# Two attentions' fixed order: keys' copies in three steps, next group's preparation a unit earlier, outputs turned last, queries copied by ScalarE in the second

## The chip, the cores and the metric

The kernel runs on one core of one Trainium2 chip. The metric is the device time in microseconds, and less is better. TensorE (PE; its weight load is PEld), VectorE (DVE), ScalarE (ACT), GpSimd (POOL) and SyncE (SP, which issues the DMAs) each take their own list of instructions in order, and wait for each other on semaphores.

## The reference

Sixteen sequences of 128 tokens with 128 channels pass through four layers: two attentions across to a context, each followed by a feed-forward part. All is FP32.

```python
x = x + xattn0(layernorm(x), ctx)      # 16 heads of 8
x = x + ffn(layernorm(x))              # 384 hidden, weights dequantized
x = x + xattn1(layernorm(x), ctx)      # biases, layernorm of each head of q and k, rope on q
x = x + moe(layernorm(x))              # 16 experts, gated q, k, v, causal attention

def xattn0(x, ctx):                    # xattn1 normalizes and rotates the heads first
    q, k, v = heads(x @ Wq.T), heads(ctx @ Wk.T), heads(ctx @ Wv.T)
    att = softmax(q @ k.T / sqrt(8))
    return merge(att @ v) @ Wo.T
```

## The kernel before, in words

The order is written out by hand. The sixteen samples are four groups of four (`GROUP = 4`). In an attention a sample has four units, each of four heads, so a group has 16 (`UNITS`). `core` runs over n = 0 to 15, and each engine goes through the same `core` with its own steps; the groups 1 and 2 are one body that is looped over, group 0 and 3 stand outside. L0 is the first attention, L1 the second, and the four layers run one after another.

At n of a group g:

- TensorE does the scores of unit n + 6 (L707: queries QT against KD, the keys in a block-diagonal spread over four heads). VectorE takes the negated maximum of each row from PSUM (L1287, `negm`).
- TensorE does the transposed scores of unit n (L718 adds the maximum, L720 multiplies KT, the keys, with QD, the spread queries). ScalarE takes the exponential into P (L997).
- At every second n, TensorE multiplies P with V for two units (L735).
- At n = 2, 6, 10, 14 a sample's output is turned (L744, `step_o`); one unit later it is normalized by VectorE (ON) and turned back (L749, `step_on`; ScalarE copies it to OT, L1008); one more and it is projected (L753, `step_out`); then VectorE adds it to X (L1313, `step_add`). OS is the copy of the output out of PSUM (ScalarE, L1004).
- VectorE turns a sample's maxima in `step_mt` (L1296) two units ahead of the sample's first.

Beside it, a group prepares the next one. Its steps hang at fixed n in the table `WHEN`, one set for each attention, and a time of 16 or more is n - 16 of the next group: `stats` (L1147), `var` and `xh` normalize the tokens (GpSimd takes the power, `rstd`, L553); `xt` turns them on TensorE (L650), ScalarE copies them to XT (L949; the tile is ATT in the second attention); `project` makes q, k and v of a sample (L679, L680) into bank 6 or 7; in the first attention ScalarE and VectorE then split q and k into high and low parts (`hi`, L942, and `lo`, L1181). In the second attention a longer chain lies between: bias on VectorE (L1211), squares on GpSimd (L578), sums on VectorE (L1216), a logarithm and an exponential on ScalarE (L964, L966), a Newton step (L1225 to L1228), scaling (L1245) and rotation (L1250 to L1264) on VectorE, for sample 0 by itself and for samples 1 to 3 together (`rest1`, `rest2`), the keys' scale and shift on GpSimd (L585, L588), and the split last.

`turn` transposes a sample's split q into bank 6 and its k into bank 7 (L692, eight products). `move1` copies q to QT on VectorE (L1197, `q_sb`) and two of four slices of k to KD on ScalarE (L979, L980). `move2` copies the other two (L983, L984) and all of k to KT (L985), and only then gives `k_sb`:

```python
def move2(s):
    nc.scalar.copy(*k_block(s, 2))
    nc.scalar.copy(*k_block(s, 3))
    nc.scalar.copy(KT[:, s].rearrange("p t k -> p (t k)"), bank[SIDE[1]][:]).then_inc(L.k_sb, 1)
```

Both banks have to be free for the next `turn`. SP spreads QT to QD by four DMAs a sample when `q_sb` is given. The steps of the output stand ahead of the side steps of the same n on every engine. On GpSimd the power of group g + 1 stands behind the fourth V move of group g, which waits for P·V of the group before.

## Time and profile before

| | us |
|---|---|
| median of three runs | 583.61 |
| lowest, highest | 581.51, 585.3 |
| profiled execution, its time | 585.62 |
| its span | 583.8 |
| mean granted clock of TensorE, share of full speed | 0.904 |

The busy shares of the span are 76% for TensorE, 73% for VectorE, 54% for ScalarE and 25% for GpSimd. The first attention runs from about 8 to 184 us, the feed-forward part to 232, the second attention to 416, the experts to the end. The lines of the profile are those of the kernel before. A row of the timeline is start, duration, engine, line, operation, output <- inputs, count, and in brackets the idle time ahead of it with what ended it. A row of waits is: who <- for whom, total, times, longest. The durations are of one profiled execution.

### The profile page before, as it was taken

What the parts mean: (1) busy time and instruction counts of PE and PEld (TensorE: products, weight loads), DVE (VectorE), ACT (ScalarE), POOL (GpSimd) and SP (SyncE); (2) the same over time, 40 slices, a digit from 0 to 9 for tenths busy, and PEclk for the clock granted to TensorE, in tenths of its full rate; (3) what the DMA queues carried; (4) which work ended last, traced back from release to release, by engine and by line L of the source; (5) the groups of instructions that cost most, each with busy time, mean ns of one, the idle gap of its engine ahead of it and who ended that gap; (6) DMA issues with size and microseconds to landing.
All of it is one profiled execution on the core that took longest, in us unless ns stands there. A gap on an engine that the chain in (4) does not pass through costs nothing.

```text
span 583.8 us, 10390 instructions
## 1 busy us (share of the span) xinstructions
PE 445.9 (76%) x3466; PEld 349.0 (60%) x3466; DVE 424.7 (73%) x1150; ACT 313.2 (54%) x725; POOL 144.4 (25%) x135
## 2 busy tenths in 40 slices
PE   1678887778667876594985886788677888999787
PEld 1445665556445755363664664565576777788676
DVE  7386665765885887878778778777478898884644
ACT  1477775866933213664664664775444716528230
POOL 5100100100522031333033023010262643534600
PEclk9789988998978989687797797899879999999898
DMA  7511101210100000111011010010000000000000
GB/s 202 175 38 38 37 19 46 42 41 18 37 19 1 2 10 10 37 24 31 19 38 37 19 37 18 18 37 20 1 1 0 1 1 20 1 1 19 2 14 23
DMA packets 24523, 16.80 MB, mean 29 GB/s; under 512 B 4129, under 2 KB 22177, under 8 KB 24353
## 3 DMA queue, kind: packets, MB, share of 16 engines
q1 hardware_dynamic: 24480, 16.26, 11.0%
q8 instruction: 23, 0.38, 0.3%
q14 instruction: 20, 0.16, 0.1%
HBM read 6.82 MB, written 1.05 MB: 13 GB/s over the span
## 4 chain that ended last, share of the span: by engine, by line
PE 34%; DVE 33%; issue 18%; ACT 9%; POOL 4%; DVEq 0%; POOLq 0%; ACTq 0%
PE bank L692 4%; PE bank L892 4%; DVE negm L1287 3%; DVE XH L1170 3%; PE bank L707 2%; PE bank L836 2%; PE bank L735 2%; PE bank L720 2%; DVE QK L1181 2%; DVE TH L1583 2%; PE bank L837 2%; PE bank L838 2%; PE bank L718 2%; DVE MT L1296 1%; DVE wide L1467 1%
## 5 line engine op out<-in xcount | busy, mean ns | idle before, releaser
L1287 DVE TENSOR_REDUCE negm<-bank 128x4 bf16<-128x512 f32 x128 | 86.9, 687 | 31.3 <-PE bank L707 30.1
L997 ACT ACTIVATE P<-bank 128x512 f32<-128x512 f32 x128 | 76.5, 601 | 44.6 <-PE bank L720 44.4
L707 PE MATMUL bank<-KD,QT 128*128 128x512 f32 x128 | 69.3, 547 | 27.9 <-DVE QT L1197 11.4
L720 PE MATMUL bank<-QD,KT 128*128 128x512 f32 x128 | 64.9, 507 | 0.0
L692 PE MATMUL bank<-ident,QK 128*128 128x128 f32 x256 | 45.1, 335 | 15.5 <-ACT KT L985 5.4
L718 PE MATMUL bank<-MT,sel 128*128 128x128 bf16 x512 | 54.2, 232 | 0.0
L836 PE MATMUL bank<-wqkv_hi,QK 128*128 128x384 f32 x128 | 49.1, 383 | 3.3 <-DVE wide L1465 2.9
L692 PEld LDWEIGHTS bank<-ident,QK 128*128 128x128 f32 x256 | 38.2, 176 | 19.8 <-issue 13.3
L707 PEld LDWEIGHTS bank<-KD,QT 128*128 128x128 f32 x128 | 27.8, 221 | 35.9 <-issue 17.2
L718 PEld LDWEIGHTS bank<-MT,sel 128*128 128x128 bf16 x512 | 31.9, 104 | 23.4 <-issue 18.5
L837 PE MATMUL bank<-wqkv_lo,QK 128*128 128x384 f32 x128 | 45.4, 355 | 0.0
L838 PE MATMUL bank<-wqkv_hi,QK 128*128 128x384 f32 x128 | 45.2, 353 | 0.0
L553 POOL TENSOR_TENSOR rstd<-vpe,mhalf 128x4 f32<-128x4 f32 x16 | 16.2, 1013 | 111.2 <-DVE vpe L1164 111.1
L735 PE MATMUL bank<-P,V 128*32 128x128 f32 x1024 | 42.6, 286 | 0.0
L892 PE MATMUL bank<-wmo,TH 128*128 128x128 f32 x256 | 36.7, 294 | 4.9 <-DVE TH L1583 4.9
L892 PEld LDWEIGHTS bank<-wmo,TH 128*128 128x128 f32 x256 | 35.3, 208 | 7.5 <-issue 4.8
L1467 DVE SCALAR_TENSOR_TENSOR wide<-bank,RW,wide 128x192 f32<-128x192 f32 x80 | 28.6, 411 | 13.5 <-PE bank L838 12.1
L1074 ACT ACTIVATE P<-bank,RW 128x192 f32<-128x192 f32 x64 | 22.3, 433 | 26.1 <-PE bank L838 26.0
L735 PEld LDWEIGHTS bank<-P,V 128*32 128x32 f32 x1024 | 24.9, 112 | 16.6 <-issue 15.5
L979 ACT CAST KD<-bank 32x512 fp32r<-32x512 f32 x32 | 18.3, 573 | 30.1 <-PE bank L692 30.1
L563 POOL TENSOR_TENSOR V<-VR,ones 128x128 f32<-128x128 f32 x16 | 7.3, 456 | 108.7 <-PE bank L735 101.6
L1583 DVE TENSOR_TENSOR TH<-ATT,bank 128x512 f32<-128x512 f32 x32 | 21.6, 684 | 11.4 <-PE bank L892 5.9
(197 smaller groups left out, 1058.7 us busy)
## 6 DMA issues: line engine op xcount, KB each, us to landing
QD<-QT SPq DMA_DIRECT2D x128, 64.0 KB, 2.0
CT<-ctx_dram SPq DMA_DIRECT2D x8, 256.0 KB, 3.2
wide<-wqkv_dram SPq DMA_DIRECT2D x1, 1536.0 KB, 6.5
X<-x_dram SPq DMA_DIRECT2D x4, 256.0 KB, 5.2
out_dram<-X SPq DMA_DIRECT2D x4, 256.0 KB, 2.0
wmo<-wmo_dram SPq DMA_DIRECT2D x1, 512.0 KB, 6.9
wkv<-wkv_dram SPq DMA_DIRECT2D x2, 128.0 KB, 3.4
HT<-wg_dram SPq DMA_DIRECT2D x1, 192.0 KB, 5.4
```

The source lines that it names most:

```text
L692: i = nc.tensor.transpose(bank[SIDE[w]][:, t * S:(t + 1) * S], QK4[:, s, w, 4 * t:4 * t + 4].rearrange("p h a d -> p (h a d)"), ident[:])
L707: nc.tensor.matmul(bank[S_BANK[n % 2]][:], QT[:, s, t, :], KD[:, s % 2, t].rearrange("p j k -> p (j k)"), start=True, stop=True).then_inc( ...
L718: nc.tensor.matmul(dst[:, j * S:(j + 1) * S], sel[:, 4 * t + j, :], MT[:, s, :], start=(j == 0), stop=False, skip_group_check=True)
L720: nc.tensor.matmul(dst[:], KT[:, s, t, :], QD[:, s % 2, t].rearrange("p j q -> p (j q)"), start=False, stop=True, skip_group_check=True).t ...
L735: i = nc.tensor.matmul(bank[O_BANK][32 * j:32 * j + 32, t * S:(t + 1) * S], V[:, s, 4 * t + j, :], P[:, n % PRING, j * S:(j + 1) * S], sta ...
L836: nc.tensor.matmul(dst, hi, w_hi, start=True, stop=False)
L837: nc.tensor.matmul(dst, hi, w_lo, start=False, stop=False)
L838: nc.tensor.matmul(dst, lo, w_hi, start=False, stop=True).then_inc(M.y_ps, 1)
L892: i = nc.tensor.matmul(bank[OUT_BANK][:, s * C:(s + 1) * C], MX[:, c % 2, s * S:(s + 1) * S], wmo[:, c, :], start=(c == 0 and s == 0), sto ...
L997: nc.scalar.activation(P[:, n % PRING, :], bank[ST_BANK[n % 2]][:], ACT.Exp, scale=SCORE_SCALE)\
L1287: V_.tensor_reduce(negm[:, s, 4 * t:4 * t + 4], bank[S_BANK[n % 2]][:].rearrange("p (j k) -> p j k", j=4), AX, ALU.max, negate=True).then_ ...
L1467: last = V_.scalar_tensor_tensor(acc, y, w, acc, ALU.mult, ALU.add)
```

## The change

It has five parts. (1) The keys' copies are in three steps: `move1` two slices of KD, `move2` the other two and `k_sb`, `move3` KT with a semaphore of its own, `kt_sb`. Scores wait for `k_sb`; the transposed scores, the next `turn` and the next projection into bank 7 wait for `kt_sb`. (2) The preparation is up to one unit earlier in both tables. (3) TensorE, alone of the engines that run `core`, takes the side steps ahead of the output's steps of the same n. (4) In the second attention ScalarE copies q to QT (`move_q`), and VectorE no longer does. (5) On GpSimd the power of the next group stands ahead of the fourth V move of this one.

```diff
@@ core @@
-                if of(through):
+                if of(through) and not side_first:
                     group, unit = of(through)
                     (step_o, step_on, step_out, step_add)[phase](group, unit // TILES)
                 for step, *which in side.get(n, ()):
                     step(*which)
-        WHEN = ({"stats": 0, "var": 0, "xh": 1, "xt": 3, "project": (3, 4, 5, 6), "lo": (3, 4, 5, 7),
-                 "turn": (7, 10, 14, 17), "move1": (7, 11, 14, 17), "move2": (8, 12, 15, 18)},
-                {"stats": 0, "var": 0, "xh": 1, "xt": 2, "project": (3, 4, 4, 5), "sum": (3, 4, 4, 5), "newton": 6,
-                 "scale_k": 6, "scale_q": 6, "rope1": 6, "rope2": 6, "hi": (6, 9, 10, 12), "lo": (6, 9, 11, 13), "rest1": 7,
-                 "rest2": 7, "turn": (8, 10, 13, 16), "move1": (8, 11, 14, 17), "move2": (8, 11, 14, 18)})
+                if of(through) and side_first:
+                    group, unit = of(through)
+                    (step_o, step_on, step_out, step_add)[phase](group, unit // TILES)
+        WHEN = ({"stats": 0, "var": 0, "xh": 1, "xt": 2, "project": (2, 3, 4, 5), "lo": (2, 3, 4, 5),
+                 "turn": (6, 10, 14, 17), "move1": (6, 10, 14, 17), "move2": (7, 11, 15, 18), "move3": (8, 12, 16, 18)},
+                {"stats": 0, "var": 0, "xh": 1, "xt": 2, "project": (2, 3, 3, 4), "sum": (3, 3, 4, 4), "newton": 5,
+                 "scale_k": 5, "scale_q": 5, "rope1": 5, "rope2": 5, "hi": (5, 8, 10, 12), "lo": (5, 9, 11, 13), "rest1": 6,
+                 "rest2": 7, "turn": (6, 10, 13, 16), "move_q": (6, 10, 13, 16), "move1": (6, 10, 13, 16), "move2": (7, 11, 14, 17), "move3": (8, 12, 15, 17)})
@@ gpsimd @@
                 for s in range(GROUP):
+                    if s == GROUP - 1 and more:
+                        token_rstd(L, g + 1)
                     pool.wait_ge(L.v_ready, GROUP * g + s + 1)
...
-                if not first:
-                    token_rstd(L, g)
@@ tensor @@
                 def k_moved(n):
-                    wait(pe, L.k_sb, n)
+                    wait(pe, L.kt_sb, n)
...
                         if t == 0:
                             pe.wait_ge(L.q_sb, GROUP * g + s + 1)
-                            k_moved(GROUP * g + s + 1)
+                            pe.wait_ge(L.k_sb, GROUP * g + s + 1)
...
                             pe.wait_ge(L.mt_sb, GROUP * g + s + 1)
+                            pe.wait_ge(L.kt_sb, GROUP * g + s + 1)
@@ scalar @@
                         wait(act, L.s_ps, UNITS * g + TILES * (s - 1))
-                        wait(act, L.st_ps, UNITS * (g - 1) + TILES * (s + 1))
                         nc.scalar.copy(*k_block(s, 0))
                         nc.scalar.copy(*k_block(s, 1))
+                    def move_q(s):
+                        act.wait_ge(L.q_ps, GROUP * g + s + 1)
+                        wait(act, L.st_ps, UNITS * (g - 1) + TILES * (s + 1))
+                        nc.scalar.copy(QT[:, s].rearrange("p t q -> p (t q)"), bank[SIDE[0]][:]).then_inc(L.q_sb, 1)
                     def move2(s):
                         nc.scalar.copy(*k_block(s, 2))
-                        nc.scalar.copy(*k_block(s, 3))
-                        nc.scalar.copy(KT[:, s].rearrange("p t k -> p (t k)"), bank[SIDE[1]][:]).then_inc(L.k_sb, 1)
+                        nc.scalar.copy(*k_block(s, 3)).then_inc(L.k_sb, 1)
+                    def move3(s):
+                        wait(act, L.st_ps, UNITS * (g - 1) + TILES * (s + 1))
+                        nc.scalar.copy(KT[:, s].rearrange("p t k -> p (t k)"), bank[SIDE[1]][:]).then_inc(L.kt_sb, 1)
@@ vector @@
                     def move1(s):
+                        if layer == 1:
+                            return
                         dve.wait_ge(L.k_ps, GROUP * g + s + 1)
```

How the order moves at three places. In the second attention's loop on TensorE, before, from the turned output of n = 6 (OS is the output's copy, ON the normalized one, QK the split q and k, whose transposes are `turn`):

```order
L744 MATMUL bank<-ident,OS 128x128 x4
...
L707 MATMUL bank<-KD,QT 128x512
L718 MATMUL bank<-MT,sel 128x128 x4
L720 MATMUL bank<-QD,KT 128x512
L735 MATMUL bank<-P,V 32x128 x8
L749 MATMUL bank<-ident,ON 128x128
...
L707 MATMUL bank<-KD,QT 128x512
...
L718 MATMUL bank<-MT,sel 128x128 x4
L720 MATMUL bank<-QD,KT 128x512
L753 MATMUL bank<-wo,OT 128x128
L692 MATMUL bank<-ident,QK 128x128 x8
```

The same place now, from the scores of n = 6:

```order
L712 MATMUL bank<-KD,QT 128x512
L724 MATMUL bank<-MT,sel 128x128 x4
L726 MATMUL bank<-QD,KT 128x512
L697 MATMUL bank<-ident,QK 128x128 x8
L750 MATMUL bank<-ident,OS 128x128 x4
...
L712 MATMUL bank<-KD,QT 128x512
L724 MATMUL bank<-MT,sel 128x128 x4
L726 MATMUL bank<-QD,KT 128x512
L741 MATMUL bank<-P,V 32x128 x8
L755 MATMUL bank<-ident,ON 128x128
```

The first `turn` of the next group has moved from the end of n = 8, behind all three steps of the output, to n = 6 ahead of them.

In the same loop on ScalarE, before, from the exponential of n = 0 to the copy of the turned tokens (ATT) at n = 2:

```order
L997 ACTIVATE P<-bank 128x512
...
L997 ACTIVATE P<-bank 128x512
...
L1004 COPY OS<-bank 128x512
...
L979 CAST KD<-bank 32x4x128
L980 CAST KD<-bank 32x4x128
...
L997 ACTIVATE P<-bank 128x512
L983 CAST KD<-bank 32x4x128
L984 CAST KD<-bank 32x4x128
L985 CAST KT<-bank 128x512
...
L949 COPY ATT<-bank 128x512
```

And now:

```order
L1011 ACTIVATE P<-bank 128x512
...
L991 CAST QT<-bank 128x512
...
L985 CAST KD<-bank 32x4x128
L986 CAST KD<-bank 32x4x128
...
L1011 ACTIVATE P<-bank 128x512
L1018 COPY OS<-bank 128x512
L994 CAST KD<-bank 32x4x128
L995 CAST KD<-bank 32x4x128
L999 CAST KT<-bank 128x512
...
L1011 ACTIVATE P<-bank 128x512
...
L956 COPY ATT<-bank 128x512
```

The queries' copy and the first two of KD have moved ahead of the exponential of n = 1, and the copy to ATT stays behind all of them.

In the first attention's loop on TensorE, before, from the turned output of n = 2 to the first projection (the turned tokens' four products read XH):

```order
L744 MATMUL bank<-ident,OS 128x128 x4
...
L707 MATMUL bank<-KD,QT 128x512
...
L718 MATMUL bank<-MT,sel 128x128 x4
L720 MATMUL bank<-QD,KT 128x512
L735 MATMUL bank<-P,V 32x128 x8
L749 MATMUL bank<-ident,ON 128x128
...
L650 MATMUL bank<-ident,XH 128x128
...
L679 MATMUL bank<-wq,XT 128x128
L680 MATMUL bank<-wkv,CT 128x256
```

And now, from the scores of n = 2:

```order
L712 MATMUL bank<-KD,QT 128x512
...
L724 MATMUL bank<-MT,sel 128x128 x4
L726 MATMUL bank<-QD,KT 128x512
...
L655 MATMUL bank<-ident,XH 128x128
...
L684 MATMUL bank<-wq,XT 128x128
L685 MATMUL bank<-wkv,CT 128x256
...
L750 MATMUL bank<-ident,OS 128x128 x4
```

The tokens' transposes and the first projection have moved from the end of n = 3 to n = 2, ahead of the output's transposes and of the scores, P·V and ON of n = 3.

## Rows read from the trace of the kernel before

**Rows 1.** Windows: length, then PE, PEld, DVE, ACT, POOL busy, clock, DMA
```profile
70.00:109.20 39.20, 32.05 (x307) 23.49 (x305) 24.64 (x74) 27.04 (x58) 2.84 (x5) 0.91 0.16 35
...
293.00:338.00 45.00, 34.66 (x304) 24.79 (x304) 35.40 (x100) 27.18 (x60) 9.98 (x14) 0.85 0.14 31
```

**Rows 2.** Timeline of VectorE: statistics at the start of a group
```profile
70.03 0.86 DVE L1147 BATCH_NORM_STATS2 stats<-X 128x6 f32 x4
...
109.16 0.86 DVE L1147 BATCH_NORM_STATS2 stats<-X 128x6 f32 x4
...
292.91 0.86 DVE L1147 BATCH_NORM_STATS2 stats<-X 128x6 f32 x4
...
337.85 0.86 DVE L1147 BATCH_NORM_STATS2 stats<-X 128x6 f32 x4
```

**Rows 3.** Waits, 31 to 170 us: us in total, times, longest
```profile
DVE negm L1287 <- PE bank L707: 17.2, 20, 1.8
...
PE bank L707 <- ACT KT L985: 7.8, 5, 1.7
...
PEld bank L735 <- issue: 6.6, 26, 0.4
```

**Rows 4.** Waits, 248 to 400 us, same columns
```profile
PE bank L753 <- ACT OT L1008: 13.7, 7, 3.6
...
PE bank L749 <- DVE ON L1305: 6.9, 7, 1.8
...
PE bank L707 <- DVE QT L1197: 7.6, 3, 2.9
...
DVE SM L1170 <- POOL rstd L553: 2.3, 2, 1.2
```

**Rows 5.** Timeline, second attention, last projection to next group's scores
```profile
305.87 0.60 PE L680 MATMUL bank<-wkv,CT 128*128 128x256 f32 x2
...
310.68 0.28 DVE L1225 TENSOR_TENSOR ha<-hv,hy 128x128 f32<-128x128 f32 x1
...
314.10 0.71 ACT L942 CAST QK<-wide 128x256 fp32r<-128x256 f32 x2 [4.62 <-DVE wide L1264]
...
314.84 0.76 DVE L1181 TENSOR_TENSOR QK<-wide,QK 128x256 fp32r<-128x256 f32 x2 [0.78 <-ACT QK L942]
...
320.64 0.78 DVE L1264 TENSOR_TENSOR wide<-T,ropeC 128x384 f32<-128x384 f32 x1
...
322.75 0.79 PE L707 MATMUL bank<-KD,QT 128*128 128x512 f32 x1 [2.31 <-DVE QT L1197]
```

**Rows 6.** Windows: after a wait in either attention
```profile
96.10:99.50 3.40, 3.40 (x20) 2.76 (x22) 1.38 (x4) 0.34 (x1) 0.00 (x0) 0.53 0.00 0
...
315.50:322.70 7.20, 4.93 (x32) 3.70 (x32) 7.10 (x12) 4.93 (x10) 3.43 (x4) 0.50 0.01 2
322.70:328.00 5.30, 5.25 (x24) 4.45 (x24) 3.71 (x12) 1.20 (x4) 0.00 (x0) 0.50 0.00 0
```

**Rows 7.** Groups of instructions, 256 to 370 us: busy us, mean ns
```profile
L997 ACT ACTIVATE P<-bank 128x512 f32<-128x512 f32 x40 | 24.1, 603 | 13.8 <-PE bank L720 13.7
...
L1197 DVE CAST QT<-bank 128x512 fp32r<-128x512 f32 x9 | 6.1, 680 | 0.0
...
L985 ACT CAST KT<-bank 128x512 fp32r<-128x512 f32 x9 | 5.3, 587 | 0.1
L984 ACT CAST KD<-bank 32x512 fp32r<-32x512 f32 x9 | 5.2, 579 | 0.1
```

**Rows 8.** Timeline of TensorE, first attention
```profile
26.04 0.77 PE L707 MATMUL bank<-KD,QT 128*128 128x512 f32 x1 [3.18 <-ACT KT L985]
...
94.79 0.49 PE L707 MATMUL bank<-KD,QT 128*128 128x512 f32 x1 [1.68 <-ACT KT L985]
...
115.71 0.33 PE L749 MATMUL bank<-ident,ON 128*128 128x128 f32 x1 [1.39 <-DVE ON L1305]
...
117.31 0.48 PE L679 MATMUL bank<-wq,XT 128*128 128x128 f32 x2 [0.75 <-ACT XT L949]
```

More of the change, by code:

```diff
@@ L382, in wait, with core @@
                 engine.wait_ge(semaphore, value)
-        def core(g, step_scores, step_mt, step_pv, step_o, step_on, step_out, step_add, side):
+        def core(g, step_scores, step_mt, step_pv, step_o, step_on, step_out, step_add, side, side_first=False):
             has_prev = not isinstance(g, int) or g > 0
@@ L553, in token_rstd, with move_v @@
                 nc.gpsimd.tensor_tensor(rstd[:], vpe[:], mhalf[:, 0:GROUP], ALU.pow).then_inc(L.rstd_ready, 1)
-            def move_v(L, layer, g, first):
+            def move_v(L, layer, g, first, more):
                 for s in range(GROUP):
+                    if s == GROUP - 1 and more:
+                        token_rstd(L, g + 1)
                     pool.wait_ge(L.v_ready, GROUP * g + s + 1)
@@ L566, in move_v, with prepare @@
                     i.then_inc(L.v_moved, 1)
-            def prepare(L, layer, g, first):
-                if not first:
-                    token_rstd(L, g)
+            def prepare(L, layer, g, first, more=True):
                 if layer == 1:
@@ L589, in prepare @@
                             .then_inc(L.k_ready, 1)
-                move_v(L, layer, g, first)
+                move_v(L, layer, g, first, more)
             def attention(L, layer):
                 prepare(L, layer, 0, True)
-                with pool.Fori(1, GROUPS) as g:
+                with pool.Fori(1, GROUPS - 1) as g:
                     prepare(L, layer, g, False)
+                prepare(L, layer, GROUPS - 1, False, more=False)
             token_rstd(L0, 0)
@@ L756, in group @@
                 def group(g, extra):
-                    core(g, step_scores, skip, step_pv, step_o, step_on, step_out, skip, with_more(side_steps(layer, g, prepare), extra))
+                    core(g, step_scores, skip, step_pv, step_o, step_on, step_out, skip,
+                         with_more(side_steps(layer, g, prepare), extra), side_first=True)
                 if early:
```

9 lines of the change are left out of this document (5 added, 4 removed).

## The prediction, on record before the run

> **What bounds the kernel now.** I call the cores of the two attentions A0 (L0) and A1 (L1), a step of the core loop a unit (16 to a group of four samples), and count units from a group's first, n=0. First the stretches: in a middle group of A0 TensorE is busy 32.05 of 39.2 us, VectorE 24.64, ScalarE 27.04; in a middle group of A1 34.66, 35.40 and 27.18 of 45 [rows 1]. No engine is full, so a group is as long as its hand-overs; its length is the distance of VectorE's statistics of one group from those of the next, 39.1 us in A0 and 44.9 in A1 [rows 2]. Then the waits. In A0 the scores (L707) wait for ScalarE's copy of the keys' transposes, KT L985, five times for 7.8 us in all [rows 3]. In A1 TensorE waits for three things: the turned output OT (13.7 us in 7), ON (6.9 in 7) and the queries' copy QT by VectorE (7.6 in 3) [rows 4]. All three belong to one chain, which the timeline shows: the last projection of a group leaves TensorE at 306.47; the head norm and rotation go through GpSimd, VectorE and ScalarE; ScalarE, which waits 4.62 us at 314.10 for the rotation, has OT's copy queued behind; VectorE ends the split at 315.60; and the next group's first scores start at 322.75, behind VectorE's rotation of the other three samples, which ends at 321.42, one maximum and QT's copy [rows 5]. Last the clock: in the 12.5 us from 315.5 on it is granted at 0.50, the level of 1.2 GHz, and in A0 at 0.53 in the 3.4 us after such a wait [rows 6].
>
> **A0: the keys' wait goes.** Now scores wait for the four KD copies and for KT, though they read KD alone, and the copies start a unit after the transposes. The new program frees scores after the fourth KD copy, 0.59 us sooner [rows 7], and starts copying in the unit of the transposes, a unit sooner. Together that covers the wait of 1.68 at 94.79 [rows 8]. A stalled unit also hides time that TensorE otherwise loses between its instructions (6.6 us in 26 ahead of P·V's weights alone, 0.25 each [rows 3]), so I count 1.3 to 1.4 for each of two waits in a group: 2.65. (Four of the five waits of the row are in the groups, two each; the first group's two are put down to "issue" in the profile.) What comes in place: the first projection now stands right behind XT's transposes, in the same unit n=2, without the scores, P·V and ON that stood between. ScalarE reaches XT's copy only behind exp(2), two KD copies and KT (0.6 + 2 x 0.58 + 0.59 = 2.4 us, then the copy 0.59 [rows 7]). Walked with these durations from the start of the third group TensorE stands about 3.3 us there, where it now loses 1.39 for ON and 0.75 for XT [rows 8]; the later waits for the last split (turn of sample 0, a unit earlier) come out equal. Unit 8 then starts 0.5 us later than now. Net 2.1 a group, three groups: **-6.3**. The half-clock stretch at 96.1 followed one such wait [rows 6]; without it about 1 us more: -1. At A0's start, scores wait 3.18 at 26.04 for the same copy [rows 8]; KT's 0.59 drops out there and once more at 31.58: **-1**. Bounds for A0: if only the 0.59 of KT counts, 6 x 0.59 = 3.5 less the 1.5 that XT's place may cost, -2; if all six waits of 1.4 to 1.7 go and XT's is free, -10.
>
> **A1: the chain is moved up, and one wait put in place of three.** The last projection is at n=4, not 5, and TensorE meets turn(0) at n=6 ahead of the output's three steps, not at n=8 behind them. Walked from the statistics (0 us):
> - XH no longer waits for GpSimd's rstd (1.15 us each [rows 4]), since that power now comes ahead of the fourth V move, nor for QT's copy (0.68). So XT's transposes come some 1.8 us sooner. But ScalarE has to get through exp(0), QT, four KD, KT, exp(1), OS and exp(2) before XT: 3 x 0.60 + 0.59 + 2.3 + 0.59 + 0.59 = 5.9 us of work without a gap [rows 7], so the first projection waits some 2.5 us. The last projection ends at 13.0, now at 306.47 - 292.91 = 13.6.
> - From there to the end of the split: now 315.60 - 306.47 = 9.1 us, in which VectorE, ahead of the Newton step, also turns the maxima and does a maximum and ON (about 2.0; the Newton step starts at 310.68 [rows 5]). Those now come later; one maximum and one addition (0.9) stay: 8.0. So the split ends at 21.0, now 22.7. TensorE stands for about 5.4 us at turn(0); now it stands twice, 1.7 for ON and 3.6 for OT.
> - From there to the first scores of the next group: now 7.15 (to 322.75). VectorE loses QT (0.68) but has the turned maxima, one maximum and ON behind the split (2.0), and waits about 1.4 for the output's transposes, which TensorE now does after turn(0): 9.8 us. They start at 30.8, now 29.8: 1 us **later**.
> - From there to the next statistics: now 15.1, of which 5.3 at half clock [rows 6]. The copies start a unit earlier, and TensorE has worked for nine us by then, so I expect full clock: about 2 us less. More isn't to be had, since ScalarE, with QT on top (4 x 0.59 a group), works there without a gap. 13.0.
> Sum 43.8 instead of 44.9, three groups: **-3.4**. At A1's start the first scores wait for QT behind the rotation; ScalarE's copy is there about 0.7 earlier: -0.7. Bounds: if the clock stays low and ScalarE's added copies all lie on the path, 44.9 + 2 = +6 for the three; if the merged wait turns out shorter by the output's steps and the clock is full throughout, 41.5 = -10.
>
> On the clock: after these two waits TensorE restarts at 0.50 and stays there for 12.5 us, a further wait of 2.31 included [rows 5, 6]. The Trainium skill says the same in "TensorE: Matmul & The Clock Gate" ("HAM oscillation — how this bites in real kernels"): idle gaps between bursts cost the clock afresh each time. By that rule TensorE would leave the one longer wait at turn(0) cold, as now. The rows show the same start; how soon it recovers afterwards is rival (5).
>
> The last groups and the two other stages keep their steps; only output steps and extras change places, behind each other: 0.
>
> **Sum.** -6.3 - 1 - 1 - 3.4 - 0.7 = -12.4. The profiled execution took 585.62, 2.0 above the median 583.61; 583.61 - 12.4 = 571.2, and since none of my added waits can be read off a row, I round to **572** (-2.0%).
>
> **Rivals.** (1) Only A0 gains; in A1 what the copies give is taken back by the wait for XT and the later output, 44.9 as now: -8.3 from A0 alone and less if XT's wait there is longer: 575 to 580. For it: the first scores of the next group do come later in my sum. (2) Slower: ScalarE becomes the bound of A1. It has 18 us spare a group [rows 1], but its spare time lies where it waits for the rotation; from the rotation's end to XT's copy it works through, and VectorE is relieved of QT where it had slack. Price: 2.4 of copies and 2.0 of the merged wait, 4.4 x 3 = +13, less 8: 589. It decides from the point where the wait for XT exceeds 4 us a group. (3) The clock: with the stalls of A0 gone and A1 warm from turn(0) on, each group loses another 2 us: 560 to 566. (4) The change doesn't do what it says: the scores aren't released earlier since they wait for VectorE's maxima anyway; but VectorE's maxima wait for the scores, 17.2 us in 20 waits [rows 3], so it is unlikely: 583. (5) The clock doesn't recover in A1: the wait at turn(0) and the one before the next group's scores leave it at 0.50 as long as now, the 2 us that I took for the last stretch don't come, 6 in three groups: 577.
>
> **Chances.** Forecast (566 to 575) 0.44, (1) 0.18, (2) 0.08, (3) 0.13, (4) 0.06, (5) 0.11. The range reaches over (1), (5) and most of (3): 562 to 582. A measurement of this kernel can tell about 1% from nothing. Faster by over 1% is under 577.8: forecast, (3), somewhat over half of (5) and a third of (1), 0.70; within 1% the rest of these and (4), 0.23; slower 0.07.
>
> **What would show it.** In A0 the waits of L707 for the keys (7.8 us) are nearly gone, and the first projection waits 2 to 3.5 us for XT; the statistics are 34 to 37 us apart. In A1 L753's wait for OT and L707's for QT are gone, and the first transposes (L692) wait 5 to 6 us for the split; statistics 43 to 44.5 apart; VectorE's wait for rstd is 0; VectorE's busy time is 11 us less and ScalarE's 9 more, for 16 copies. I am wrong if ScalarE's queue makes XT's copy later than that, or if the clock in A1's second half stays at 0.5.

## Result and the profile after

The changed kernel takes 579.34 us (median of 10 runs, 577.88 to 580.58), the kernel before 582.56 (10 runs, 580.13 to 585.3): ratio 0.9938, 95% interval 0.9911 to 0.9965. That is 0.6% faster, within the 1% that the prediction calls nothing; forecast were 572 and 2%. The time is inside the range of 562 to 582, but the likeliest case did not happen.

The page of the profiled execution (579.68 us, span 577.9; its columns: busy us, share, instructions) shows the shift of work that the prediction counted (11 and 9): VectorE is busy 10.4 us less than before, ScalarE 10.0 more.

```profile
span 577.9 us, 10382 instructions
...
PE 449.4 (78%) x3466; PEld 351.7 (61%) x3466; DVE 414.3 (72%) x1134; ACT 323.2 (56%) x741; POOL 144.2 (25%) x135
```

The timeline of VectorE has the statistics, the places where a group starts; these answer to [rows 2].

```profile
67.22 0.86 DVE L1161 BATCH_NORM_STATS2 stats<-X 128x6 f32 x4
101.62 0.86 DVE L1161 BATCH_NORM_STATS2 stats<-X 128x6 f32 x4
...
161.25 0.86 DVE L1161 BATCH_NORM_STATS2 stats<-X 128x6 f32<-128x128 f32 x4
...
240.97 0.87 DVE L1161 BATCH_NORM_STATS2 stats<-X 128x6 f32<-128x128 f32 x4
...
286.14 0.86 DVE L1161 BATCH_NORM_STATS2 stats<-X 128x6 f32 x4
330.89 0.86 DVE L1161 BATCH_NORM_STATS2 stats<-X 128x6 f32 x4
...
378.09 0.86 DVE L1161 BATCH_NORM_STATS2 stats<-X 128x6 f32<-128x128 f32 x4
```

A middle group of A0 lasts 34.4 us instead of 39.1, and the last statistics of A0 come at 161.25 instead of 170.19: 8.9 us earlier, where 8.3 were forecast. (One execution tells this to some 3 us only: with the same new steps in A0 they come at 159.25 in e1 and e4 and at 161.45 in e12, and with the old ones at 173.06 in e2.) A1 went the other way. Its three groups take 45.17, 44.75 and 47.20 us (before 43.79, 44.94 and 44.17): 137.1 instead of 132.9, +4.2, where -3.4 was forecast. What is left of the 5.9 us between the two profiled executions lies outside: +0.8 between the attentions, -2.0 behind the last statistics of A1. Of the -2.0, 0.6 is A1's last group (30.6 instead of 31.2 us; e2, which has the change in A1 alone, has 30.6 too). No step of the change explains the rest; the profiled execution of before (585.62) lay 3.1 above its median, that of after 0.3.

The timeline of A0's TensorE answers to [rows 8]: the keys' waits of 1.68 are gone, at most 0.42 is left in that group (1.07 once in the group ahead of it), ON's and XT's waits are merged into one of 2.06 for XT, and at A0's start 2.58 stands for 3.18.

```profile
24.57 0.76 PE L712 MATMUL bank<-KD,QT 128*128 128x512 f32 x1 [2.58 <-ACT KD L995]
...
69.08 1.06 PE L697 MATMUL bank<-ident,QK 128*128 128x128 f32 x8 [0.42 <-ACT KT L999]
...
74.45 0.55 PE L684 MATMUL bank<-wq,XT 128*128 128x128 f32 x2 [2.06 <-ACT XT L956]
...
85.29 1.07 PE L697 MATMUL bank<-ident,QK 128*128 128x128 f32 x8 [1.02 <-DVE QK L1195]
```

The waits of A1, 245 to 400 us, answer to [rows 4]: those of L753 (now L759) for OT, 13.7 us, and of L707 for QT, 7.6, are gone, and ON's 6.9 has become 0.3. In their place stand 16.7 for the split (turn of sample 0), 7.5 for the tokens' transposes ATT (the prediction's XT), 7.0 for the maxima, and one on VectorE, 15.9 for the output's transposes (L750).

```profile
PE bank L697 <- DVE QK L1195: 16.7, 5, 5.4
...
DVE osum L1319 <- PE bank L750: 15.9, 10, 4.1
...
PE bank L684 <- ACT ATT L956: 7.5, 3, 2.7
...
PE bank L712 <- DVE negm L1303: 7.0, 4, 2.6
```

The timeline of the middle group of A1, from its statistics at 286.14 to the next group's first scores and the second `turn` behind them (all engines, cut to the chain). It answers to [rows 5]. The first two rows are the scores and the second `turn` of the group ahead of it, for comparison with the last two.

```profile
272.46 0.55 PE L712 MATMUL bank<-KD,QT 128*128 128x512 f32 x1 [2.58 <-DVE negm L1303]
...
273.84 1.97 PE L697 MATMUL bank<-ident,QK 128*128 128x128 f32 x8
...
292.95 0.59 ACT L956 COPY ATT<-bank 128x512 f32<-128x512 f32 x1
...
293.67 0.79 PE L684 MATMUL bank<-wq,ATT 128*128 128x128 f32 x2 [2.54 <-ACT ATT L956]
...
294.25 1.06 PE L685 MATMUL bank<-wkv,CT 128*128 128x256 f32 x2
...
295.11 1.06 PE L750 MATMUL bank<-ident,OS 128*128 128x128 f32 x4
...
296.20 0.26 DVE L1319 RECIPROCAL osum<-bank 128x16 f32<-128x16 f32 x1 [3.98 <-PE bank L750]
...
300.54 0.60 PE L685 MATMUL bank<-wkv,CT 128*128 128x256 f32 x2
...
308.10 0.76 DVE L1195 TENSOR_TENSOR QK<-wide,QK 128x256 fp32r<-128x256 f32 x2 [0.78 <-ACT QK L949]
...
308.92 1.97 PE L697 MATMUL bank<-ident,QK 128*128 128x128 f32 x8 [5.27 <-DVE QK L1195]
...
318.19 0.49 PE L712 MATMUL bank<-KD,QT 128*128 128x512 f32 x1 [1.63 <-DVE negm L1303]
...
319.66 1.09 PE L697 MATMUL bank<-ident,QK 128*128 128x128 f32 x8 [0.44 <-DVE QK L1195]
```

Read from the statistics: first projection at 7.5 (waited 2.54), last projection's end at 301.14 - 286.14 = 15.0, split's end at 22.7, scores at 32.1, next statistics at 44.8. The wait has the forecast size, but its end is followed by products at half clock (L685 at 1.06 us for two, at full clock 0.60 as at 300.54), and behind them by the output's transposes, for which VectorE stood 3.98 us. From the first projection to the end of the last it takes 7.5 us, where before took 5.4.

The second `turn` differs between the groups: 1.09 us here, behind a wait of 1.63 for the maxima (`negm`), and 1.97, half clock, behind one of 2.58 in the group ahead and one of 2.29 in the group behind.

### The profile page after: what moved, and what is told of

It is laid out like the page before. It is cut to its first block, busy times and chain, and to the rows that moved or that the text cites. A ratio compares the mean times of both kernels' runs of the same rounds, so it can differ in the third digit from the quotient of the medians.

```text
span 577.9 us, 10382 instructions
## 1 busy us (share of the span) xinstructions
PE 449.4 (78%) x3466; PEld 351.7 (61%) x3466; DVE 414.3 (72%) x1134; ACT 323.2 (56%) x741; POOL 144.2 (25%) x135
## 4 chain that ended last, share of the span: by engine, by line
PE 45%; DVE 29%; ACT 14%; issue 9%; POOL 2%; ACTq 0%; DVEq 0%; POOLq 0%
PE bank L697 6%; PE bank L899 4%; PE bank L741 3%; PE bank L712 3%; PE bank L726 3%; PE bank L750 3%; PE bank L724 3%; DVE XH L1184 2%; PE bank L685 2%; ACT P L1011 2%; PE bank L684 2%; PE bank L843 2%; ACT KT L999 2%; PE bank L845 2%; DVE TH L1599 2%
## 5 line engine op out<-in xcount | busy, mean ns | idle before, releaser
L712 PE MATMUL bank<-KD,QT 128*128 128x512 f32 x128 | 69.2, 547 | 13.7 <-DVE negm L1303 8.3
L697 PE MATMUL bank<-ident,QK 128*128 128x128 f32 x256 | 42.7, 322 | 38.6 <-DVE QK L1195 23.3
L697 PEld LDWEIGHTS bank<-ident,QK 128*128 128x128 f32 x256 | 34.9, 166 | 47.1 <-DVE QK L1195 27.0
L843 PE MATMUL bank<-wqkv_hi,QK 128*128 128x384 f32 x128 | 49.4, 386 | 2.9 <-DVE wide L1481 2.5
L557 POOL TENSOR_TENSOR rstd<-vpe,mhalf 128x4 f32<-128x4 f32 x16 | 16.2, 1012 | 139.1 <-DVE vpe L1178 139.1
L845 PE MATMUL bank<-wqkv_hi,QK 128*128 128x384 f32 x128 | 46.3, 362 | 0.0
L724 PEld LDWEIGHTS bank<-MT,sel 128*128 128x128 bf16 x512 | 32.0, 104 | 22.7 <-issue 16.6
L899 PE MATMUL bank<-wmo,TH 128*128 128x128 f32 x256 | 35.2, 286 | 4.9 <-DVE TH L1599 4.9
L1483 DVE SCALAR_TENSOR_TENSOR wide<-bank,RW,wide 128x192 f32<-128x192 f32 x80 | 28.6, 410 | 14.4 <-PE bank L845 12.9
L899 PEld LDWEIGHTS bank<-wmo,TH 128*128 128x128 f32 x256 | 33.8, 200 | 7.4 <-issue 4.7
L741 PEld LDWEIGHTS bank<-P,V 128*32 128x32 f32 x1024 | 25.0, 112 | 16.7 <-issue 15.8
L1319 DVE RECIPROCAL osum<-bank 128x16 f32<-128x16 f32 x32 | 8.2, 256 | 34.2 <-PE bank L750 34.0
L750 PE MATMUL bank<-ident,OS 128*128 128x128 f32 x128 | 23.9, 319 | 7.8 <-DVE X L1329 5.9
L843 PEld LDWEIGHTS bank<-wqkv_hi,QK 128*128 128x128 f32 x128 | 26.7, 209 | 4.4 <-DVE wide L1481 2.8
```

The costliest lines, as they stand in the source:

```text
L697: i = nc.tensor.transpose(bank[SIDE[w]][:, t * S:(t + 1) * S], QK4[:, s, w, 4 * t:4 * t + 4].rearrange("p h a d -> p (h a d)"), ident[:])
L712: nc.tensor.matmul(bank[S_BANK[n % 2]][:], QT[:, s, t, :], KD[:, s % 2, t].rearrange("p j k -> p (j k)"), start=True, stop=True).then_inc( ...
L724: nc.tensor.matmul(dst[:, j * S:(j + 1) * S], sel[:, 4 * t + j, :], MT[:, s, :], start=(j == 0), stop=False, skip_group_check=True)
L741: i = nc.tensor.matmul(bank[O_BANK][32 * j:32 * j + 32, t * S:(t + 1) * S], V[:, s, 4 * t + j, :], P[:, n % PRING, j * S:(j + 1) * S], sta ...
L750: i = nc.tensor.transpose(bank[M_BANK][:, t * S:(t + 1) * S], OS[:, s, t * S:(t + 1) * S], ident[:])
L843: nc.tensor.matmul(dst, hi, w_hi, start=True, stop=False)
```

## The experiments

Each is the changed kernel with the edit shown in its main lines, unless it says otherwise. "Before" is the kernel before on the same chip; ratios have 95% intervals. A difference from the changed kernel, or of two experiments, is one of medians, partly from different chips, on which before's medians lie between 581.58 and 582.96; taken by the ratios it comes out up to 1.6 us otherwise, and differences of 1 to 3 us are hardly clear of the intervals. Times of a group are read from the statistics, as above.

**Which attention.** The first two runs take the change apart: `e1` has A0's table and order new and A1 as before, `e2` the reverse.

```diff
 # e1, second row of WHEN (e2: the first row instead), as before the change
-                 "project": (2, 3, 3, 4), "sum": (3, 3, 4, 4), "newton": 5,
+                 "project": (3, 4, 4, 5), "sum": (3, 4, 4, 5), "newton": 6,
...
 # and for that layer alone
-                            pe.wait_ge(L.k_sb, GROUP * g + s + 1)
+                            pe.wait_ge(L.kt_sb, GROUP * g + s + 1)
-                         with_more(side_steps(layer, g, prepare), extra), side_first=True)
+                         with_more(side_steps(layer, g, prepare), extra))
...
```

The layer that is left as before also has KT copied with the fourth slice, the queries' copy and GpSimd's power in their old places.

> The first attention as in the changed kernel, the second as before. Theory: the whole gain lies in the first attention and the second takes part of it back, so this is faster than the changed kernel: 576 to 577 us against 582.6 of before (-1.0%). Rival: both attentions gained a little and the profiled run of before was only a long one; then this is slower than the changed kernel, 581.

Measured: 574.99 us against 581.58, ratio 0.9852 [0.981, 0.9894]: -6.6. As its theory says, A0's gain is real.

> The first attention as before, the second as in the changed kernel. Theory: slower than before, +2 to +3 us (585), since the last projection of a group comes 1.4 us later than before at a distance of 15.0 from the statistics. Rival: 1 to 2 us faster than before.

Measured: 583.54 against 581.58, 1.0019 [0.9988, 1.0051]: +2.0, an interval that holds 0. Its three groups of A1 take 132.9 us, as before. So A1's part is worth nothing to a small loss; by the ratios of the whole change (0.9938) and of e1 (0.9852), behind A0's new part it costs 0.0086 x 582 = 5.0, where the ratios' intervals reach 1.6 and 2.4 us to either side. The last projections end 14.0, 15.2 and 15.0 us behind the statistics in e2, late as in the changed kernel; its groups are shorter behind that point (see the table below e12).

**Where in A1.** `e3` gives the queries' copies back to VectorE; `e4` moves the projections of samples 0 and 2 a unit later (from n=2 to n=3 and from n=3 to n=4) and the sum of sample 1 with them, on every engine. The last projection stays at n=4.

```diff
 # e3
-                        steps.update(newton=newton, hi=hi, move_q=move_q)   # ScalarE copies QT
+                        steps.update(newton=newton, hi=hi)                  # VectorE does, in turn with its own steps
 # e4, table of A1
-                 "project": (2, 3, 3, 4), "sum": (3, 3, 4, 4)
+                 "project": (3, 3, 4, 4), "sum": (3, 4, 4, 4)
```

> The changed kernel, but VectorE copies the queries in the second attention, as it does in the first. If ScalarE's queue ahead of the turned tokens' copy sets the second attention's group, this takes 0.6 us off the wait of the first projection in each group and is 1 to 2 us faster than the changed kernel (578). If VectorE's chain sets it, 0.7 us a copy come back, two of them between the split and the next scores, and it is 2 to 4 us slower (582).

Measured: 588.07 against 581.58, 1.0082 [1.0055, 1.011]. That is 8.7 us more than the changed kernel, twice the most that was expected. Its first projections wait 0.75 us at most, so ScalarE's queue was relieved as the first case has it, and the kernel is slower all the same. But this is not before's place for VectorE's copy: the changed table has the copy in the same unit as its transposes for all four samples, before's has it a unit behind them for samples 1 to 3, and behind the whole rotation for sample 0. What the run prices is that place; e14 below shows the waits.

> The changed kernel, but in the second attention the first two projections are made at n=3 and the last two at n=4, so the turned output, the scores, the transposed scores and P.V of n=3 stand between the tokens' transposes and the first projection. Theory (TensorE idles 2.5 us for the tokens' copy, then runs at half clock, with the output's transposes held up behind): the wait is under 1 us, the last projection ends 13.0 to 13.5 us after the statistics instead of 15.0, and three groups give -3 to -5 us: 575. Rival (the distance is set by the hand-overs of the projections themselves): no change from the changed kernel, 579.

Measured: 563.07 against 581.58, 0.9673 [0.9629, 0.9717]: 16.3 us less than the changed kernel, three times the expected gain. The three groups take 40.5, 40.9 and 41.0, together 14.7 less. The timeline of its middle group (statistics at 280.60):

```profile
285.44 0.63 PE L752 MATMUL bank<-ident,OS 128*128 128x128 f32 x4
...
286.77 0.64 PE L743 MATMUL bank<-P,V 128*32 128x128 f32 x16
...
287.40 0.59 ACT L958 COPY ATT<-bank 128x512 f32<-128x512 f32 x1
...
288.13 0.48 PE L686 MATMUL bank<-wq,ATT 128*128 128x128 f32 x2 [0.71 <-ACT ATT L958]
...
291.35 0.60 PE L687 MATMUL bank<-wkv,CT 128*128 128x256 f32 x2
...
299.73 1.97 PE L699 MATMUL bank<-ident,QK 128*128 128x128 f32 x8 [5.26 <-DVE QK L1203]
...
308.85 0.50 PE L714 MATMUL bank<-KD,QT 128*128 128x512 f32 x1 [1.11 <-DVE negm L1311]
...
310.31 1.09 PE L699 MATMUL bank<-ident,QK 128*128 128x128 f32 x8 [0.43 <-DVE QK L1203]
```

The copy ATT comes at the same point of the group in both (6.8 us), and so does the first projection (7.5). But here TensorE has done the output's transposes and a unit of scores and P·V in the meantime, waits 0.71 instead of 2.54, and goes on at full clock, two products of L686 at 0.48. The windows show it: first the 7.5 us up to the first projection, then the stretch to the end of the last one (length, then busy us of PE, PEld, DVE, ACT, POOL, granted clock, DMA). The changed kernel:

```profile
286.10:293.60 7.50, 4.17 (x42) 3.05 (x42) 5.51 (x24) 6.75 (x14) 2.74 (x3) 0.97 0.14 30
293.60:301.20 7.60, 7.45 (x52) 5.75 (x52) 3.60 (x10) 2.01 (x6) 1.84 (x3) 0.80 0.17 36
```

With the projection at n=3:

```profile
280.60:288.10 7.50, 6.00 (x68) 4.38 (x68) 6.52 (x27) 6.81 (x15) 2.76 (x3) 1.00 0.14 30
288.10:292.00 3.90, 3.87 (x26) 3.35 (x26) 2.30 (x6) 1.72 (x6) 1.39 (x3) 1.00 0.33 69
```

TensorE is busy 1.83 us less ahead of the projection, and needs 7.6 us instead of 3.9 behind it. Half of the 3.7 is work that was left lying during the wait; the clock of 0.80 is about 7.6 x 0.20 = 1.5. It can be counted: both pairs of windows hold the same 94 instructions of TensorE, which keep it busy 11.62 us in the changed kernel and 9.87 in e4. So 1.83 us are idle time, 1.75 are the same work done slower, and with 0.1 more of gaps in the second stretch that is the 3.7.

**What the wait at n=2 costs, piece by piece.** `e5` keeps the projection at n=2 and puts the output's transposes ahead of it; `e6` fills the wait with useless transposes; `e12` does both.

```diff
 # e5: group() of TensorE
-                         with_more(side_steps(layer, g, prepare), extra), side_first=True)
+                         with_more(side_steps(layer, g, prepare), extra),
+                         side_first=(lambda n: not (layer == 1 and n == 2)))
 # e6: ahead of the tokens' transposes in A1, groups 1 to 3
+                            for s in range(GROUP * 4):
+                                nc.tensor.transpose(bank[SIDE[0]][...], XHS[1][:, s % GROUP, :], ident[:])
```

> The changed kernel, but in the second attention at n=2 alone the output's transposes stand ahead of the tokens' transposes and the first projection. VectorE then does ON while TensorE waits for the tokens' copy, and does not idle 4 us for it. If the held-up output is what makes the wait expensive, the last projection ends about 1.5 us sooner and the kernel is 4 to 5 us faster than the changed one (575). If the wait and the half clock behind it are what costs, 0 to 1 us (578.5).

Measured: 574.7 against 582.07, 0.9865 [0.9829, 0.9901], 4.6 less than the changed kernel; groups 45.2, 44.1, 44.0.

> The changed kernel with useless work in the wait: in the second attention the tokens' four transposes are made five times over (the first four times without a signal, the same values), 16 more products a group. If the half clock after the wait costs, it is now granted in full at the first projection, which ends 0.7 us sooner, and the kernel is 3 to 4 us faster than the changed one (575.5). If only the order costs, it is the same or up to 1 us slower (580).

Measured: 576.86 against 582.07, 0.9883 [0.9836, 0.9931], 2.5 less, with runs from 571.57 to 578.68, so hardly clear of the changed kernel. The first projection runs at full clock (its row below) and waits 0.75; the second `turn`, the last row, runs at half clock behind 2.25 us of waiting for the maxima:

```profile
292.23 0.48 PE L690 MATMUL bank<-wq,ATT 128*128 128x128 f32 x2 [0.75 <-ACT ATT L962]
...
315.32 0.50 PE L718 MATMUL bank<-KD,QT 128*128 128x512 f32 x1 [2.25 <-DVE negm L1315]
...
316.78 1.97 PE L703 MATMUL bank<-ident,QK 128*128 128x128 f32 x8 [0.40 <-DVE QK L1207]
```

> The changed kernel with both halves of the explanation at once: at n=2 of the second attention the output's transposes ahead of the side steps (574.7 us alone) and the useless repeats of the tokens' transposes in the wait (576.9 alone). If the held-up output and the half clock are two separate costs, the gains of 4.6 and 2.5 us add up: 572. If they are the same one seen twice: 574 to 575.

Measured: 577.87 against 582.17, 0.9884 [0.9839, 0.993], 9 runs from 570.13 to 579.11. Neither expectation holds: the two gains do not add up. The traces show where they went. The table has A1's three groups of one execution each, in us: the end of the last projection, counted from the group's statistics; the wait of the next group's first scores for the maxima; the length of the second `turn`; and the time from the last projection's end to the next statistics.

| | last projection ends | scores' wait | second `turn` | from there to the next statistics |
|---|---|---|---|---|
| changed | 14.4, 15.0, 16.2 | 2.58, 1.63, 2.29 | 1.97, 1.09, 1.97 | 30.7, 29.8, 31.0 |
| e2 | 14.0, 15.2, 15.0 | 1.09, 1.17, 1.28 | 1.09, 1.09, 1.09 | 29.6, 29.6, 29.6 |
| e4 | 11.1, 11.4, 11.4 | 1.23, 1.11, 1.11 | 1.09, 1.09, 1.09 | 29.4, 29.6, 29.6 |
| e5 | 14.4, 13.1, 14.4 | 2.58, 2.28, 1.12 | 1.97, 1.97, 1.09 | 30.7, 31.0, 29.6 |
| e6 | 13.1, 13.9, 13.5 | 1.95, 2.25, 2.34 | 1.80, 1.97, 1.97 | 31.3, 31.0, 31.0 |
| e12 | 13.1, 13.9, 13.7 | 1.95, 2.24, 2.39 | 1.77, 1.97, 1.97 | 31.3, 31.0, 30.9 |

e12's last projections end no sooner than e6's, so the order of the output's transposes gives nothing beside the useless work. And of the 5 us that both gain up to that point in three groups they lose 1.7 to 1.8 behind it: all their groups have a slow second `turn` and take 31 us from there, where e4's take 29.6. From the start of the first `turn` to those scores it is 9.1 to 9.4 us in every row: where TensorE is through with its work sooner, it waits longer for the maxima, and the next `turn` is the slow one. Which form a group takes isn't set by A1's order alone, as e2 and the changed kernel have the same and differ; what sets it stays open. It may also be what spreads these runs: e12's fastest (570.13) has a mean granted clock of 0.922, its profiled one (578.46) 0.899.

**Is the clock at the split's wait worth filling?** `e8` is e4 with 40 useless transposes on TensorE ahead of the turn of sample 0.

```diff
+                        if s == 0 and layer == 1 and not (isinstance(g, int) and g == 0):
+                            pe.wait_ge(L.v_ready, GROUP * g + GROUP)
+                            for r in range(40):
+                                nc.tensor.transpose(bank[SIDE[0]][...], ident[:], ident[:])
```

> The kernel with the second attention's first projections at n=3 (563.1 us), and 40 useless transposes ahead of the first turn of a group in the second attention, where TensorE waits 5.3 us for VectorE's split. If the clock after that wait costs, the turn takes 1.1 instead of 1.97 us and the following units run at full clock, with the maxima 1.3 us sooner: 3 to 4 us less in three groups, 559.5. If the useless work lasts longer than the wait, or VectorE's rotation sets the next scores anyway: 563 or more.

Measured: 564.34 against 582.07, 0.9689 [0.9649, 0.9729]: no gain over e4 (563.07). TensorE's timeline shows why:

```profile
299.89 1.09 PE L703 MATMUL bank<-ident,QK 128*128 128x128 f32 x8 [0.91 <-DVE QK L1207]
...
307.86 0.50 PE L718 MATMUL bank<-KD,QT 128*128 128x512 f32 x1 [2.40 <-DVE negm L1315]
...
309.32 1.97 PE L703 MATMUL bank<-ident,QK 128*128 128x128 f32 x8 [0.33 <-DVE QK L1207]
```

The turn is at full clock, 1.09 instead of 1.97, but the engine then waits 2.40 for the maxima instead of 1.11, and the second turn is the one at half clock, 1.97 where e4 has 1.09. The half-clock stretch moved; it did not go.

**Both attentions later.** `e7` is e4 and, in A0, the projection and split of sample 0 at n=3; `e11` is e7 with the output's steps ahead of the side steps again on TensorE in A1, `e16` in A0 too.

```diff
 # e7, table of A0 (A1 as in e4)
-        "project": (2, 3, 4, 5), "lo": (2, 3, 4, 5)
+        "project": (3, 3, 4, 5), "lo": (3, 3, 4, 5)
 # e11 (e16: in both)
-                         with_more(side_steps(layer, g, prepare), extra), side_first=True)
+                         with_more(side_steps(layer, g, prepare), extra), side_first=layer == 0)
```

> The first projection at n=3 in the first attention too (projections at 3, 3, 4, 5), on top of the kernel that has it in the second (563.1 us). In the first attention the wait of 2.06 us for the tokens' copy is covered by the scores and P.V of n=3. Theory: 2 us less in each of three groups, 557. Rival: there the chain to the first turn is short and the wait comes back at the turn as a wait for the last split: 562 to 563.

Measured: 556.05 against 582.07, 0.9548 [0.9511, 0.9586], 7.0 less than e4, as its theory has it. The wait for XT in each of three groups falls from some 2.0 us to 0.68, 0.24 and 0.24. So in A0 a group gains 2.3, little more than the wait of 2 us, where in A1 it gains 5.4.

> The kernel with the first projections at n=3 in both attentions (556.1 us), but in the second attention TensorE does the output's steps ahead of the side steps again. At n=6 the output's transposes then run while the split is awaited, so VectorE's ON doesn't wait 1.43 us: if that counts, 3 to 4 us less, 552.5. If it moves the wait to somewhere else on the chain (the turned output's copy is behind ScalarE's split again), 556 or more, up to 565.

Measured: 552.69 against 582.17, 0.9492 [0.9452, 0.9532]; groups of A1 39.2 to 39.3. This is the best version, 5.1% below before and, by the ratios, 4.5% below the changed kernel.

> The kernel with the first projections at n=3 and the output's steps ahead in the second attention (552.7 us), with the output's steps ahead in the first too. In the first attention the order on TensorE carried 2.2 us of the gain with the projection at n=2, where the output's steps waited; with the projection at n=3 the wait for ON stands ahead of the turn again: 553 to 555. If the order has no price left: 552.

Measured: 552.7 against 582.96, 0.9492 [0.9461, 0.9523], the same as e11.

**The other parts of A0**, with A1 as before (that is, against e1's 574.99): `e9` without the output's steps turned last, `e10` with KT copied right behind the fourth slice and the scores waiting for it again.

```diff
 # e9
-                         with_more(side_steps(layer, g, prepare), extra), side_first=True)
+                         with_more(side_steps(layer, g, prepare), extra), side_first=False)
 # e10
-                            pe.wait_ge(L.k_sb, GROUP * g + s + 1)
+                            pe.wait_ge(L.kt_sb, GROUP * g + s + 1)
```

> As the kernel with the change in the first attention alone (575.0 us), but there TensorE keeps the output's steps ahead of the side steps. If the split of the keys' copy and the earlier copies carry the first attention's gain of 6.6 us, this is as fast or 1 to 2 us faster, since the output's transposes of n=2 no longer stand behind the wait for the tokens' copy: 573 to 575. If the order on TensorE carries it: 578 or more.

Measured: 577.21 against 582.17, 0.9895 [0.9851, 0.9939]: about 2 us of A0's gain, though its interval and e1's overlap.

> As the kernel with the change in the first attention alone (575.0 us), but the scores wait for KT as before, and KT is copied directly behind the fourth slice. The copies still start a unit earlier. Theory of the prediction: the earlier start covers most of the wait, so 0 to 2 us are lost (576). If the separate semaphore carries the gain: 579 to 581.

Measured: 574.27 against 582.17, 0.9856 [0.9815, 0.9896]: no price of the separate semaphore can be seen in A0. At A0's start the scores wait 3.19 us for KT again (2.58 with the semaphore), but inside the groups they don't wait for it; so the earlier copies cover the two waits of 1.68 by themselves. The 1 us that the prediction gives the start is less than the interval can tell.

**The other parts, on e7** (556.05): `e13` with GpSimd's power behind the fourth V move again, `e14` with QT by VectorE in A1, `e15` with KT behind the fourth slice and the scores waiting for it in both.

```diff
 # e13
-                    if s == GROUP - 1 and more:
-                        token_rstd(L, g + 1)     # back to the head of the next prepare()
 # e14: as e3.  e15: as e10
```

> The kernel with the first projections at n=3 in both attentions (556.1 us), with GpSimd's power back behind the fourth V move in both. With the wait for the tokens' copy covered, the tokens' normalization is early enough only if rstd is: VectorE waits 1.2 us again. If ScalarE's queue sets the tokens' copy anyway, 0 to 1 us; if the transposes set it, +3 us (559).

Measured: 559.38 against 582.96, 0.96 [0.957, 0.9629]: +3.3, as its second case has it.

> As e7 (556.1 us), but the queries of the second attention are copied by VectorE. In the kernel as changed this cost 8.7 us. If that was the stretch behind the next group's first scores, where VectorE's copy stands between its splits and maxima, it costs as much here: 563 to 565. If it only came from clock or from the place of the first projection: 557 to 559.

Measured: 572.87 against 582.96, 0.9821 [0.9782, 0.9859]: +16.8, more than any theory had. In the profiles three groups of A1 take 132.2 us instead of 122.4, and from the last of the four statistics at A1's start to those of its first full group it is 45.7 instead of 41.7. The rows below are VectorE's of e14 behind the turn of sample 0, which starts at 301.70, and further down its last two copies of QT in that group, with the next group's statistics:

```profile
305.06 1.02 DVE L1269 TENSOR_TENSOR wide<-wide,ha 128x384 f32<-128x384 f32 x2
...
306.20 0.69 DVE L1221 CAST QT<-bank 128x512 fp32r<-128x512 f32 x1
...
307.40 1.04 DVE L1274 TENSOR_TENSOR T<-wide,ropeA 128x384 f32<-128x384 f32 x1
...
320.33 0.69 DVE L1221 CAST QT<-bank 128x512 fp32r<-128x512 f32 x1 [0.94 <-PE bank L699]
...
325.99 0.69 DVE L1221 CAST QT<-bank 128x512 fp32r<-128x512 f32 x1 [1.19 <-PE bank L699]
326.59 0.86 DVE L1169 BATCH_NORM_STATS2 stats<-X 128x6 f32 x4
```

And those of e7, where that turn starts at 292.51:

```profile
293.67 0.59 ACT L993 CAST QT<-bank 128x512 fp32r<-128x512 f32 x1 [1.51 <-PE bank L699]
...
295.87 1.02 DVE L1269 TENSOR_TENSOR wide<-wide,ha 128x384 f32<-128x384 f32 x2
...
297.62 0.55 DVE L1274 TENSOR_TENSOR T<-wide,ropeA 128x384 f32<-128x384 f32 x1
```

In e7 ScalarE, idle for the transposes, takes QT 1.2 us behind the turn's start; in e14 VectorE's copy lies among the rotation's steps, 4.5 us behind it, and the rotation's next step starts 2.3 us behind the scaling instead of 1.8. But that is the small part: from the turn of sample 0 to the next group's first scores it is 9.6 us instead of 9.1. From those scores to the statistics it is 15.3 instead of 12.7, 2.6 us a group. There VectorE waits for the turns of samples 2 and 3 (0.94 and 1.19 us) and copies (0.69 each), and the maxima and the next statistics stand behind; at A1's start the last such wait is 2.00. In before VectorE never waited for the transposes at this copy [rows 7]. So the 9 and 17 us are the price of VectorE's copy in the unit of the turn, not of VectorE as such: before has A1's start at 41.6 with the copy on VectorE, the changed kernel at 41.4 with it on ScalarE, and e14 at 45.7. A run with VectorE's copy a unit behind the turn is missing, and so what the other engine alone is worth stays open.

> As e7 (556.1 us), but in both attentions KT is copied right behind the fourth slice and the scores wait for it. In the first attention alone this changed nothing. If the separate semaphore counts in the second, where ScalarE is busy without a gap, the scores of samples 1 to 3 come 0.6 us or more later: 558 to 560. If not, 556; it may be faster by giving the bank back sooner.

Measured: 558.25 against 582.96, 0.9563 [0.9526, 0.96], runs from 553.26 to 559.86: +2.2 by the medians, +0.9 by the ratios, not clear of the spread.

## Why the prediction was wrong, step by step

**A0 (forecast -8.3): right, a little too large.** e1 gives -6.6, and the profile of after -8.9 up to the last statistics. Of its mechanism, the earlier copies and the merged wait were right; the wait for XT, walked to 3.3 us, measured 2.06. "The new program frees scores after the fourth KD copy, 0.59 us sooner" shows at A0's start (2.58 instead of 3.18), but e10 finds no time for it. "The copies start a unit after the transposes" misread the table: in A0 that held for sample 1 alone; for sample 0 the copies moved up with their transposes.

**A1, "The last projection ends at 13.0": this step failed.** It ends at 15.0 in the middle group and at 14.4 and 16.2 in the others, 6.6 us too late in three groups, and the three groups missed their forecast of 3 x 43.8 by 5.7. The step had the wait right (2.5 forecast, 2.24 to 2.70 measured) and charged only the wait. TensorE takes its work in order, so everything behind the waiting projection was late too: 1.83 us of work left lying, then 1.75 more because the same products were done at half clock, with the output's transposes among them, for which VectorE stood 3.98 us. Moving the projections of samples 0 and 2 by a unit (e4) is worth 16.3 us. Of the 14.7 that lie in the three groups, 11.8 are the earlier end of the last projection and 2.9 lie behind it, where all three second turns run at full clock. e5 gives back 4.6 and e6 2.5, and together (e12) they do not add up. Why e4's last projections end another 2.0 to 2.5 us sooner than e12's isn't isolated further; in e12 the useless transposes take TensorE's time too.

**A1, the later steps: right but for the clock of the last.** From the last projection to the split's end it is 7.7 us (forecast 8.0), from there to the scores 9.3 to 9.4 (9.8), in all three groups. To the next statistics it is 13.7, 12.7 and 14.0 (13.0). Over three groups that is -0.9, -1.4 and +1.4 against the forecast, and with the 6.6 above it makes the 5.7.

**A1, the clock: right in one group of three.** The forecast wanted full clock behind the scores. The window of the middle group has it, with ScalarE busy 14.26 of 15 us, "without a gap" as the prediction put it. In the other two the second `turn` took 1.97 us, and the clock from there to the statistics was 0.91 and 0.87.

```profile
317.00:332.00 15.00, 11.37 (x121) 8.24 (x122) 12.39 (x37) 14.26 (x31) 0.58 (x2) 1.00 0.14 30
```

Rival (5), a clock that stays down there, occurred in these two groups in a weak form, some 1 us each and not 2; the larger clock loss came at the other wait, at n=2, where no rival had it. The Trainium skill, "TensorE: Matmul & The Clock Gate", section "HAM oscillation — how this bites in real kernels", has idle gaps make each following burst start cold; this trace agrees: L697 took 1.97 us behind 5.27 of waiting, and 1.06 where it waited 0.42. e8 adds that, in this kernel, filling one gap moved the half clock to the next.

**A1, QT on ScalarE: the other order wasn't priced.** The prediction set 2.4 us a group on ScalarE against the loss of QT's 0.68 from VectorE. With the new table the alternative is dearer than that, 8.7 us in e3 and 16.8 in e14, since VectorE would stand waiting for the turns. Against before's place on VectorE no run prices the move. Those who weigh the two engines by what one copy costs (0.59 and 0.68 [rows 7]) see 0.1 us: the Trainium skill says in "VectorE: DVE Perf Modes", section "Specifications", that ScalarE sits closer to PSUM, which agrees with that 0.1. The place in the queue made the rest of the difference.

**A1's start (forecast -0.7)** gave 0.2: from the last of the four statistics there to those of the first full group it is 41.4 us instead of 41.6.

**The rivals.** Rival (1), only A0 gains (575 to 580), is what happened; it had 0.18. Its mechanism, a wait for XT that takes back what the copies give, is the one that e4 shows. Rival (2), slower, had a longer preparation behind XT's wait too, but set its point at a wait of 4 us, where 2.5 was enough, and took ScalarE for the bound. That isn't borne out: with QT off ScalarE (e3) the projection waits 0.75 us at most and the kernel is slower. Rivals (3) and (4) did not occur.

## What to carry to other kernels

When a step is moved forward to a place where its input isn't ready, charge not its wait alone but all that stands behind it on that engine: in A1 a wait of 2.5 us a group cost about 5, and a place one unit later reached its data at the same moment after 0.7 to 1.1 us of waiting. In A0 a wait of 2 us cost 2.3, so the charge has to be walked for each place. And when a copy can go to either of two engines, look not only at which copies faster but at which is idle at the moment the data appear: to have an engine stand for them in the middle of its own chain cost 9 to 17 us here, with 0.1 us between the two copies.

## What the runs showed of the hardware

Keeping TensorE busy through a wait of 5.3 us (e8) gave full clock for one stage only: behind the next wait, of 2.40 us, the turn took 1.97 again, and the kernel was no faster (564.34 against 563.07). The half clock also needn't begin with the first product behind a wait: in e8 the scores right behind the 2.40 us took 0.50, as at full clock, and the turn at 309.32, 1.5 us later, was the slow one; in the changed kernel, behind 2.54 us, the very first products were slow (0.79 for two, 0.48 in e4). So the length of one wait did not tell which product pays. And the same order of A1 can run in two forms: in e2 all three second turns took 1.09 us, in the changed kernel two of three 1.97, with 1.2 to 1.5 us more from the last projection to the next statistics.
